# Second attention: turned probabilities in runs of 4 KB, and another order of the side work

## The edit

Two things change. First, the axes of `turned` and `probsT` are ordered so that the 1024 values of one partition in one transfer lie in one run of 4 KB at both ends, where they lay in eight runs of 512 bytes; the transpose writes, and the values read, through other strides. Second, the side work has other places. Keys are now projected first (pieces 0 and 1, in units 2 and 4), the two pieces of q follow in units 6 and 11, those of v in 9 and 14. The copies of k follow pieces 0 and 1. The spread is made in units 8 and 13 instead of 0 and 8; the division is made in units 0 and 9, the output projection in 1 and 10, and its result is added to x in the same unit instead of the one after. The first scores of a step wait for three pieces instead of four, those of its ninth unit for the fourth. The values in the second half of a step start with one tile of keys in its fourth unit instead of two.

```diff
--- before.py
+++ after.py
@@ -676,11 +676,11 @@
     UNITS = STEPS * PER_STEP
     PER_BLOCK = L1_PER * TPB
     BLOCKS = UNITS // PER_BLOCK
+    END = UNITS + 2 * PER_BLOCK
     SLOTS, PROBS, TURNED, RING = 3, 2, 2, 3
     PIECES, QK = 6, 4
-    PIECE_AT = [2, 4, 6, 10, 12, 14]
-    VALUES_AT = [[], [], [], [0, 1], [2], [3, 4], [5], [6, 7]]
-    MIX_AT, SPREAD_AT = 1, 0
+    PIECE_AT = [2, 4, 6, 11, 9, 14]
+    VALUES_AT = [[], [], [], [0, 1], [2], [3, 4], [5], [6, 7], [], [], [], [0], [1, 2], [3, 4], [5], [6, 7]]
     LOAD_AT, SPLIT_AT = 7, 8
 
     def unit(self, u):
@@ -694,6 +694,33 @@
         s, i = divmod(u, self.PER_STEP)
         if i in self.PIECE_AT and s + 1 < self.STEPS:
             return s + 1, self.PIECE_AT.index(i)
+        return None
+
+    def values_at(self, u):
+
+        n = u // self.PER_BLOCK - 1
+        return n, self.VALUES_AT[u % self.PER_STEP] if 0 <= n < self.BLOCKS else []
+
+    def block_at(self, u, first, second):
+
+        n = u // self.PER_BLOCK - 2
+        return n if 0 <= n < self.BLOCKS and u % self.PER_STEP in (first, second) else None
+
+    def divide_at(self, u):
+        return self.block_at(u, 0, 9)
+
+    def mix_at(self, u):
+        return self.block_at(u, 1, 10)
+
+    def add_at(self, u):
+        return self.block_at(u, 1, 10)
+
+    def spread_at(self, u):
+        n, i = divmod(u, self.PER_BLOCK)
+        if u % self.PER_STEP == 8 and 0 <= n - 2 < self.BLOCKS - 1:
+            return n - 2
+        if u % self.PER_STEP == 13 and n - 1 < self.BLOCKS or n == self.BLOCKS and i == 5:
+            return n - 1
         return None
 
     def weights_at(self, u, place):
@@ -719,8 +746,8 @@
         q, k_hi, k_lo = (sb(n, [P, BATCH, L1_PER, SEQ], F32R) for n in ("q", "k_hi", "k_lo"))
         v = sb("v", [P, BATCH, KT, P])
         probs = sb("probs", [P, plan.PROBS, SEQ])
-        turned = sb("turned", [P, plan.TURNED, KT, 4, TPB, 32])
-        probsT = sb("probsT", [P, plan.RING, KT, HALF])
+        turned = sb("turned", [P, plan.TURNED, 4, KT, TPB, 32])
+        probsT = sb("probsT", [P, plan.RING, 4, KT, P])
         w = [T["l1_w_sb"], sb("w", [P, 3, P])]
         w_hi, w_lo = sb("w_hi", [P, 2, 3, P], F32R), sb("w_lo", [P, 2, 3, P], F32R)
         neg_max, sums = sb("neg_max", [P, plan.PER_STEP]), sb("sums", [P, 2, plan.PER_BLOCK])
@@ -740,7 +767,7 @@
 
         def piece(n):
 
-            return slice(n // 2 * HALF, (n // 2 + 1) * HALF), n % 2
+            return slice(n % 2 * HALF, (n % 2 + 1) * HALF), n < 2
 
         def by_tile(tokens):
 
@@ -759,7 +786,7 @@
 
             def copy_keys(s, half):
                 columns = slice(half * HALF, (half + 1) * HALF)
-                sp.wait_ge(qk_taken, plan.QK * s + 2 * half + 2)
+                sp.wait_ge(qk_taken, plan.QK * s + half + 1)
                 for h, rows in enumerate(HALVES):
                     for part in (k_hi, k_lo):
                         sp.dma_start(part[HALVES[1 - h], s % BATCH, h, columns].bitcast(F32),
@@ -771,17 +798,16 @@
                     sp.wait_ge(values_done, (m - plan.RING) // L1_PER + 1)
                 for a, from_band in enumerate(BANDS):
                     for c, to_band in enumerate(BANDS):
-                        sp.dma_start(probsT[to_band, m % plan.RING, :, a * P:(a + 1) * P],
-                                     turned[from_band, m % plan.TURNED, :, c].rearrange("p k t i -> p k (t i)")
-                                     ).then_inc(quad_in[m % plan.RING], 16)
+                        sp.dma_start(probsT[to_band, m % plan.RING, a].rearrange("p k i -> p (k i)"),
+                                     turned[from_band, m % plan.TURNED, c].rearrange("p k t i -> p (k t i)")).then_inc(quad_in[m % plan.RING], 16)
 
             for half in range(QB):
                 copy_keys(0, half)
             for u in range(U):
                 if (g := plan.weights_at(u, plan.LOAD_AT)) is not None:
                     load_weights(g)
-                if (made := plan.piece_at(u)) is not None and made[1] in (1, 3):
-                    copy_keys(made[0], made[1] // 2)
+                if (made := plan.piece_at(u)) is not None and made[1] < QB:
+                    copy_keys(*made)
                 if u % QUAD == QUAD - 1:
                     place_quad(u // QUAD)
 
@@ -794,11 +820,12 @@
                 start = b * SEQ
                 pe.wait_ge(w_lo_ready, g + 1)
                 if n < plan.QK:
-                    tok = slice(start + n // 2 * HALF, start + (n // 2 + 1) * HALF)
-                    xh, xl = (hi[:, tok], lo[:, tok]) if n % 2 else (by_tile(hi[:, tok]), by_tile(lo[:, tok]))
-                    nc.tensor.matmul(bank, w_hi[:, g % 2, n % 2, :], xh, start=True, stop=False)
-                    nc.tensor.matmul(bank, w_lo[:, g % 2, n % 2, :], xh, start=False, stop=False)
-                    nc.tensor.matmul(bank, w_hi[:, g % 2, n % 2, :], xl, start=False, stop=True).then_inc(qk_products, 1)
+                    columns, is_key = piece(n)
+                    tok = slice(start + columns.start, start + columns.stop)
+                    xh, xl = (hi[:, tok], lo[:, tok]) if is_key else (by_tile(hi[:, tok]), by_tile(lo[:, tok]))
+                    nc.tensor.matmul(bank, w_hi[:, g % 2, int(is_key), :], xh, start=True, stop=False)
+                    nc.tensor.matmul(bank, w_lo[:, g % 2, int(is_key), :], xh, start=False, stop=False)
+                    nc.tensor.matmul(bank, w_hi[:, g % 2, int(is_key), :], xl, start=False, stop=True).then_inc(qk_products, 1)
                     return
                 for t in range(TPB):
                     tok = slice(start + ((n - plan.QK) * TPB + t) * P, start + ((n - plan.QK) * TPB + t + 1) * P)
@@ -811,8 +838,10 @@
             def score(u):
                 s, qb, h, t = plan.unit(u)
                 if u % plan.PER_STEP == 0:
+                    pe.wait_ge(qk_taken, plan.QK * s + 3)
+                    pe.wait_ge(keys_in, COPIES * (s + 1))
+                if u % plan.PER_STEP == plan.PER_BLOCK:
                     pe.wait_ge(qk_taken, plan.QK * (s + 1))
-                    pe.wait_ge(keys_in, COPIES * (s + 1))
                 wait(pe, probs_ready, u - plan.SLOTS + 1)
                 rows = q[:, s % BATCH, h, (qb * TPB + t) * P:(qb * TPB + t + 1) * P]
                 for c in range(0, SEQ, HALF):
@@ -830,7 +859,7 @@
                     wait(pe, attn_ready, n)
                 for h, rows in enumerate(HALVES):
                     last = nc.tensor.matmul(out_ps[rows, :], v[:, s % BATCH, k, rows],
-                                            probsT[:, (L1_PER * n + h) % plan.RING, k, :], start=k == 0, stop=k == KT - 1)
+                                            probsT[:, (L1_PER * n + h) % plan.RING, :, k, :], start=k == 0, stop=k == KT - 1)
                 if k == KT - 1:
                     last.then_inc(values_done, 1)
 
@@ -863,17 +892,16 @@
             pe.wait_ge(*T["consts_loaded"])
             score(0)
             score(1)
-            for u in range(U + plan.PER_BLOCK + 2):
-                n, i = divmod(u, plan.PER_BLOCK)
+            for u in range(plan.END):
                 if u + 2 < U:
                     score(u + 2)
-                for k in plan.VALUES_AT[i]:
-                    if 1 <= n <= plan.BLOCKS:
-                        values(n - 1, k)
-                if i == plan.SPREAD_AT and n >= 2:
-                    spread(n - 2)
-                if i == plan.MIX_AT and n >= 2:
-                    mix(n - 2)
+                n, tiles = plan.values_at(u)
+                for k in tiles:
+                    values(n, k)
+                if (n := plan.spread_at(u)) is not None:
+                    spread(n)
+                if (n := plan.mix_at(u)) is not None:
+                    mix(n)
                 if u < U and (made := plan.piece_at(u)) is not None:
                     s, p = made
                     if p < plan.QK:
@@ -897,8 +925,8 @@
                 if t == 0 and m >= plan.TURNED:
                     before = m - plan.TURNED
                     dve.wait_ge(quad_in[before % plan.RING], 256 * (before // plan.RING + 1))
-                nc.vector.transpose(turned[:, m % plan.TURNED, :, :, t, :].rearrange("p k c i -> p (k c) i"),
-                                    probs[:, u % plan.PROBS, :].rearrange("p (b i) -> p b i", i=32)).then_inc(turned_ready, 1)
+                nc.vector.transpose(turned[:, m % plan.TURNED, :, :, t, :],
+                                    probs[:, u % plan.PROBS, :].rearrange("p (k c i) -> p c k i", c=4, i=32)).then_inc(turned_ready, 1)
 
             def low(s, n, bank):
                 columns, is_key = piece(n)
@@ -936,7 +964,7 @@
             for n in range(plan.QK):
                 low(0, n, first_bank(n))
             maximum(0)
-            for u in range(U + plan.PER_BLOCK + 3):
+            for u in range(plan.END):
                 n, i = divmod(u, plan.PER_BLOCK)
                 if u + 1 < U:
                     maximum(u + 1)
```

(16 more changed lines are left out.)

## The program it belongs to

```python
x = x + _L0_attn_ref(_layernorm(x), ...)          # 16 heads of 8, causal, rope
x = x + _L0_ffn_ref(_layernorm(x), ...)           # a filter over the features
x = x + _L1_attn_ref(_layernorm(x), L1_attn_Wq, L1_attn_Wkv, L1_attn_Wo, L1_attn_bo)
x = x + _L1_ffn_ref(_layernorm(x), ...)           # 64 experts, top 6, and shared ones

# _L1_attn_ref: HEADS, DIM_HEAD = 16, 64
q = hidden_states @ Wq
kv = hidden_states @ Wkv
k, v = jnp.split(kv, 2, axis=-1)
scores = jnp.einsum('bid,bjd->bij', q, k) * scale
probs = jax.nn.softmax(scores, axis=2)
out = jnp.einsum('bij,bjd->bid', probs, v)
return _batch_to_heads(out, heads) @ Wo + bo
```

## Where the time went without the edit

| what | value |
|---|---|
| time, median of 3 (lowest, highest) | 1621.57 us (1619.51, 1627.65) |
| the profiled execution: its time, its span | 1627.01 us, 1625.3 us |
| mean granted TensorE clock | 0.908 of full speed |
| TensorE busy, share of the span | 1350.3 us, 83% |
| VectorE busy | 1301.4 us, 80% |
| ScalarE busy | 807.5 us, 50% |
| GpSimd busy | 142.3 us, 9% |
| DMA packets | 311465, of which 294080 are under 2 KB |
| queue q1 (SyncE's transfers) | 215.18 MB, 56.8% of 16 engines' time |

### Profiler output for the unedited kernel

One profiled execution on the slowest core, in us unless ns is written; L12 is line 12 of the kernel. 1 busy time (PEld: TensorE's weight loads), 2 busy tenths in 40 slices (PEclk: granted clock), 3 DMA queues, 4 the chain that ended last, 5 costly groups with the idle time before them and its releaser, 6 DMA issues. The chain is left out here.

```text
span 1625.3 us, 20086 instructions
## 1 busy us (share of the span) xinstructions
PE 1350.3 (83%) x6408; PEld 794.8 (49%) x6408; DVE 1301.4 (80%) x2123; ACT 807.5 (50%) x1324; POOL 142.3 (9%) x157
## 2 busy tenths in 40 slices
PE   6999999875688878787878787878878549999998
PEld 3444444444344434443444344444434237888886
DVE  6788888536887887888878888887887477999998
ACT  2166566633544444554445445554444225666665
POOL 3311222111000000000000000000000001111110
PEclk9899999867798999998989899998989768999999
DMA  5600010001767777877777777777677607666663
GB/s 186 205 28 27 27 53 2 2 1 26 176 158 176 165 165 179 182 168 169 179 162 177 172 181 171 172 181 176 156 161 166 149 15 167 155 154 154 154 154 78
DMA packets 311465, 216.53 MB, mean 133 GB/s; under 512 B 22080, under 2 KB 294080, under 8 KB 307200
## 3 DMA queue, kind: packets, MB, share of 16 engines
q1 hardware_dynamic: 311216, 215.18, 56.8%
q10 hardware_dynamic: 144, 0.07, 0.0%
HBM read 54.07 MB, written 9.96 MB: 39 GB/s over the span
## 5 line engine op out<-in xcount | busy, mean ns | idle before, releaser
L983 ACT ACTIVATE a_probs<-a_scores,a_neg_max 128x1024 f32<-128x1024 f32 x256 | 285.4, 1115 | 241.8 <-DVE a_neg_max L891 240.1
L891 DVE TENSOR_REDUCE a_neg_max<-a_scores 128x1 f32<-128x1024 f32 x256 | 309.9, 1211 | 96.3 <-PE a_scores L821 94.4
L900 DVE STREAM_TRANSPOSE a_turned<-a_probs 128x1024 f32<-128x1024 f32 x256 | 316.2, 1235 | 28.2 <-DMA a_probsT<-a_turned 22.4
L832 PE MATMUL a_out_ps<-a_probsT,a_v 128*64 128x512 f32 x1024 | 279.2, 660 | 54.1 <-issue 53.8
L820 PE MATMUL a_scores<-a_k_hi,a_q 128*128 128x512 f32 x512 | 236.8, 463 | 10.5 <-ACT a_probs L983 5.9
L821 PE MATMUL a_scores<-a_k_lo,a_q 128*128 128x512 f32 x512 | 217.5, 425 | 0.0
L579 ACT ACTIVATE a_probsT<-a_slots 128x1024 f32<-128x1024 f32 (+1 forms) x192 | 153.4, 811 | 113.7 <-PE a_slots L401 112.2
L820 PEld LDWEIGHTS a_scores<-a_k_hi,a_q 128*128 128x128 f32 x512 | 105.6, 206 | 117.5 <-issue 62.2
L832 PEld LDWEIGHTS a_out_ps<-a_probsT,a_v 128*64 128x64 f32 x1024 | 67.2, 146 | 186.4 <-issue 186.4
L1274 ACT ACTIVATE silu<-gate 128x512 f32<-128x512 f32 x132 | 79.0, 599 | 100.6 <-PE gate L1230 100.6
L821 PEld LDWEIGHTS a_scores<-a_k_lo,a_q 128*128 128x128 f32 x512 | 107.1, 209 | 17.6
(11 more groups left out here) (191 smaller groups left out, 2141.9 us busy)
## 6 DMA issues: line engine op xcount, KB each, us to landing
a_probsT<-a_turned SPq DMA_DIRECT2D x1024, 128.0 KB, 2.4
moe_comb<-comb_dram SPq DMA_DIRECT2D x64, 512.0 KB, 6.4
a_k_hi<-a_k_hi SPq DMA_DIRECT2D x64, 128.0 KB, 2.3
a_k_lo<-a_k_lo SPq DMA_DIRECT2D x64, 128.0 KB, 2.3
moe_w<-moe_w_dram SPq DMA_DIRECT2D x33, 192.0 KB, 4.7
a_q<-stacks_dram SPq DMA_DIRECT2D x32, 128.0 KB, 2.7
a_k<-stacks_dram SPq DMA_DIRECT2D x8, 512.0 KB, 4.4
stacks_dram<-a_probsT SPq DMA_DIRECT2D x6, 512.0 KB, 5.2
```

Of the source, the lines that this page charges most:

```text
L832: last = nc.tensor.matmul(out_ps[rows, :], v[:, s % BATCH, k, rows], probsT[:, (L1_PER * n + h) % plan.RING, k, :], start=k == 0, stop=k = ...
L891: nc.vector.tensor_reduce(neg_max[:, i:i + 1], scores[:, u % plan.SLOTS, :], axis=AX.X, op=ALU.max, negate=True).then_inc(max_ready, 1)
L900: nc.vector.transpose(turned[:, m % plan.TURNED, :, :, t, :].rearrange("p k c i -> p (k c) i"), probs[:, u % plan.PROBS, :].rearrange("p ( ...
L983: nc.scalar.activation(probs[:, u % plan.PROBS, :], scores[:, u % plan.SLOTS, :], ACT.Exp, bias=neg_max[:, j:j + 1], accum_out=sums[:, n % ...
```

## Forecast, written ahead of the run

It took SyncE's queue (44 us) and VectorE (46.1 us) as about equal floors; with some 10% coupling a step takes 51.7 us, 4.2 us less, 67 us over 16 steps: 1621.6 - 67 = 1555 us, range 1515 to 1598.

## Measured

Run time went up by 0.97%.

| | before | changed |
|---|---|---|
| median (lowest, highest) of seven executions each | 1623.28 us (1614.69, 1627.65) | 1639.87 us (1632.26, 1643.31) |
| ratio, 95% interval | | 1.0097 (1.0066 to 1.0128) |
| span of the profiled execution | 1625.3 us | 1632.5 us |
| DMA packets | 311465 | 82089 |

The two profiled executions differ by 7 us in the span, the medians by 16.6 us. Most of that gap is the work ahead of the second attention, which the change does not touch: in the profiled execution of before it ended 8.2 us later (first scores at 384.12 us against 375.96 us). From the first scores to the end of the last values is 918.9 us before and 936.2 us in the changed kernel, 17.3 us more.

A forecast was written before the change was run, and what follows sets the result against it.

The forecast's parts named there:

- the stall of TensorE in unit 2 of each block: Second attention, projection waiting for VectorE's sum: about 3 us a block, 6 us a step, most of which should go.
- the 42.9 us of VectorE waiting for scores: Second attention: VectorE's wait in 500 us, read as TensorE's standstill of 6 us a step coming back.
- the queue's issue time and VectorE's busy time are two floors: Each second-attention step: SyncE's queue at 44 us and VectorE at 46.1 us become about equal floors.
- the longer runs save 0.04 to 0.06 us in each transfer: SyncE's transfers of probabilities: 0.66 us each falls to 0.60 to 0.62 us with the gap, 3 us a step less.
- the granted clock would stay as it was: TensorE in the second attention: the prediction names no clock and gives it no size.
- The rival, that transfers with only 32 runs spread worse over the DMA engines: SyncE's queue: 0.75 us a transfer instead of 0.66, 53 us, with waits 58, giving 1655 us; slower had chance 0.08.
- The 48 transfers that it read as following each other without a gap: SyncE's queue, between its idle times in a step: transfers without a gap, so the queue is late there.
- half of 6 us of stall back and nothing from the transfers: Second attention, slow end: transfers gain nothing and only half the stall comes back, giving 1597 us.
- 49 us a step: Second attention, fast end: a step of 49 us, giving 1515 us.

## Review

### Why the prediction was wrong

It forecast 1555 us; the kernel took 1639.87 us against 1623.28 us before, a ratio of 1.0097.

**The main cause.** A step of the second attention is set by a loop: the values of a block (the product of its probabilities and v) on TensorE, then the sixteen transfers that wait for them, then the values of the next block, twice in each step. The new order of the side work gathered TensorE's idle time into one piece of about 5.4 us right ahead of the values, and so moved the time at the lower clock onto the only TensorE work that sets the period: the mean granted clock in the first 6 us of the values fell from 0.92 and 0.79 (second and first half of a step) to 0.66 and 0.63. The values stretches grew from 15.35 and 14.70 us to 16.56 and 15.58 us, 2.1 us a step, while the transfers gave back 1.1 us: 1.0 us x 16 steps = 16 us. It is shown by adding work: with 16 matmuls, the results of which nothing uses, in that wait, the changed kernel took 1602.32 us (0.9874 of before instead of 1.0097), and its stretches fell to 14.63 and 14.85 us. At the full clock the values of the new order take 14.6 and 13.6 us, those of the old 14.9 and 13.6 us, so the order made them longer by the clock alone. With the new order but the old layout the kernel took 1659.88 us (1.024), with the new layout but the old order 1609.09 us (0.9924): the loss lies in the order. The Trainium skill, "TensorE: Matmul & The Clock Gate", section "HAM oscillation — how this bites in real kernels", tells of a kernel whose matmuls wait for a DMA ahead of each group and start at the lower clock every time. The trace agrees in kind, though not every time: the granted clock was 0.50 in the 6 us after a wait of 5.10 us, and a matmul of 512 columns took 0.63 us instead of 0.40 us, but over the first 6 us of the 28 stretches the clock ranged from 0.50 to 0.77.

**That the stall of TensorE in unit 2 of each block, 3 us while it waits for a sum, comes back as time when it is removed: the step that failed.** The stall did go (57.9 us to 3.4 us in 500 us), but it lay beside the transfers. Sixteen issues of 0.66 us and 2.4 us of landing are 13 us, and in those TensorE has only about 7 us of work and VectorE about 11 us; if TensorE waits less for the sum, it waits longer for the quad, the sixteen transfers. Its wait there went from 15.2 to 91.8 us in 500 us. The forecast had read the 42.9 us of VectorE waiting for scores as caused by this stall; after the stall had gone it was 48.3 us. With waits filled by idle matmuls in both, the old order, which still has its stall, took 1587.85 us (0.9793) and the new one, without it, 1602.32 us (0.9874): a gain of 3 us a block would have made the old order slower by far more than the 0.8 us a step that the clock of these two explains. Which order is better at an equal clock these two do not say, since the first half of a step still ran slower in the new one (14.85 against 14.04 us, and 13.6 us in both where the clock was 1.00).

**That the queue's issue time and VectorE's busy time are two floors and a step goes to 51.7 us: wrong model of the bound.** Neither of them sets a step, but a loop through TensorE and the queue: values done, place free, sixteen transfers, values start. It was to be seen in the trace before, where the queue waited for the values 16 times in 500 us, 29.7 us in all, and the sixteen transfers then started at their end (756.92 us, the values ending at 756.84 us). With four places instead of three in `probsT`, which opens the loop, the changed kernel took 1603.69 us (0.9891), 2% less than with three. That is less than the 0.96 then expected; the queue, which is served in order, now waited 49.2 us in 500 us for the transposes and 24.2 us for the low part of k, which may be the rest and was not tried.

**That the longer runs save 0.04 to 0.06 us in each transfer, 3 us a step in 64 transfers: the right direction, but too large.** The issue went from 618 to 591 ns in the median, 0.03 us less, and the landing stayed at 2.4 us. Only the 16 transfers that follow the values count in the loop, which is about 0.5 us a block at most: with the layout alone changed the kernel took 1609.09 us (0.9924), 12.7 us less, where the forecast had taken 3 us off the queue in each of 16 steps. The Trainium skill, "DMA: Bandwidth & Descriptors", section "Specifications", gives 512 bytes as the least transfer for the full rate; in agreement with it, runs of 4 KB instead of 512 bytes left the landing where it was.

**That the granted clock would stay as it was: a term left at nothing without a reason.** By the lower clock the values grew by 2.1 us a step, 34 us in 16 steps, and the filling gave back 37 us; the profile before already showed matmuls of 0.63 us after a wait of 3.09 us.

**The rival, that transfers with only 32 runs spread worse over the DMA engines: did not happen.** The pace became 0.63 us a transfer (sixteen in 10.06 us), not 0.75 us. The time ended on that side for another reason.

**A reading and two sums of it do not hold.** The 48 transfers that it read as following each other without a gap took 33.82 us, 0.70 us each against 0.66 us, and a wait of 1.2 us for the values lies among them; this is the loop, which was taken for a queue that is late. With half of 6 us of stall back and nothing from the transfers, a step is 3 us shorter and the kernel takes 1574 us, not the 1597 us near which the range ended. And 49 us a step gives 1511 us, not 1515 us.

### What to carry to other kernels

Before a stall is priced, follow who waits for whom until the chain closes on itself; a stall that lies beside the longer arm of such a loop gave nothing here, and removing it only joined idle pieces into one. Ask where the joined idle time will lie: here the critical matmuls came right behind 5.4 us of it and began at a mean clock of 0.66 and 0.63, and a few matmuls into a bank that is free anyway were worth more than the order (2% here). Compare the clock of the critical stretches before a difference is put down to an order: two kernels that were both filled still differed in it. A faster transfer counts only as often as it is in the loop: 16 of 32 in a block.

### What the runs showed of the hardware

- A kernel got faster by more work on TensorE: 512 matmuls more took the changed kernel from 1639.87 to 1602.32 us, and 360 more took the one with the layout alone from 1609.09 to 1587.85 us. Their mean granted clock in the profiled executions rose from 0.907 to 0.945 and from 0.925 to 0.955.
- The lower clock can show some time after the wait: after one of 3.09 us the next matmuls still took 0.40 us, and 0.63 us came only 1.3 us on; after one of 5.10 us the first ones were already slow, and the clock of the next 6 us was 0.50.
- VectorE's transpose of 128x1024 fp32 took 1235 ns with either order of the blocks, and transfers between partitions of 128 KB landed in 2.4 us with runs of 512 bytes and of 4 KB.
